# A fused attention and feed-forward kernel: weights loaded and split in three parts, a first batch with its own order, the tail's projection started early, and TensorE kept running before the first loads

### What does this kernel compute?

```python
h = layernorm(x)                                  # per batch, 256x256
q = h @ Wq.T + bq                                 # 256x1024
k = concat(side @ Wk.T + bk, ctx @ Wgk.T + bgk)   # 512x1024
v = concat(side @ Wv.T + bv, ctx @ Wgv.T + bgv)
att = softmax(where(mask, -inf, q.k / 8))         # the mask covers the 256 side keys
x = x + (att @ v) @ Wo.T + bo
t = e4m3(bf16(layernorm(x)) / s_in)               # fp8 values, fp32 sums
x = x + bf16((t @ e4m3(W_ffn / s_k)) * s_in * s_k) + bias
```

### Which lines change?

The five weights are loaded and split in three column parts each (heads 0-3, 4-7, 8-15), with a semaphore for each part; the loads are reordered, and parts 1 and 2 are split among the steps of batch 0. The prologue makes q, k0, k1 and the scores first and v1, v0 behind them. Batch 0 has a list of its own on every engine. TensorE multiplies the identity by itself 16 times before the first transposes and 8 times behind them, into a bank that nothing reads. In the last batch the first five of eight head pairs of the output projection are made inside the batch, pairs 5 and 6 after the last outputs, pair 7 at the end; the two tiles have a bank each. In the tail VectorE does what GpSimd did (scaling, bias, last sum), and the output is stored in two halves. The loop's lists are unchanged. The long lists of batch 0 are cut here.

```diff
-PROLOGUE = [("zt_next", 0), ("q", 0), ("k0", 0), ("v0", 0), ("k1", 0), ("v1", 0)]
+PROLOGUE = [("zt_next", 0), ("k0", 0), ("q", 0), ("k1", 0), ("v0", 0), ("v1", 0)]
...
+TAIL = [("xq_prev", 0), ("ff_prev", 0)]
+TAIL_BANK = (0, 2)
...
+        W_COLS = [slice(0, GW), slice(GW, 2 * GW), slice(2 * GW, H * DK)]
+        probs_flat = probs[:].rearrange("p a b c -> p (a b c)")
+        o_t_flat, wo_flat, y_flat = (w[:].rearrange("p a b -> p (a b)") for w in (o_t, wo_sb, y))
+        W_STAGE = {
+            ("q", 0): (probs_flat, 0),
+            ("k", 0): (probs_flat, 1),
+            ("gk", 0): (probs_flat, 2),
+            ("v", 0): (o_t_flat, 0),
+            ("gv", 0): (o_t_flat, 1),
+            ("k", 1): (wo_flat, 0),
+            ("gk", 1): (wo_flat, 1),
+            ("q", 1): (wo_flat, 2),
+            ("v", 1): (wo_flat, 3),
+            ("gv", 1): (y_flat, 0),
+            ("q", 2): (o_t_flat, 2),
+            ("k", 2): (wo_flat, 0),
+            ("gk", 2): (wo_flat, 2),
+            ("v", 2): (o_t_flat, 0),
+            ("gv", 2): (wo_flat, 0),
+        }
...
-            def load_weight(n):
-                before = names.index(n) - len(stages)
-                if before >= 0:
-                    sp.wait_ge(w_split, before + 1)
-                sp.dma_start(stage[n].rearrange("p (t n) -> p t n", t=DT),
-                             w_src[n].rearrange("(t p) n -> p t n", p=P)).then_inc(w_loaded[n], 16)
-
-            def load_const(dst, src):
-                sp.dma_start(dst, src).then_inc(consts_loaded, 16)
+            def load_weight(n, part):
+                src = w_src[n].rearrange("(t p) n -> p t n", p=P)
+                sp.dma_start(stage(n, part), src[:, :, W_COLS[part]]).then_inc(w_loaded[n][part], 16)
...
             load_x(0)
-            load_weight("q")
             load_side(0)
-            load_weight("k")
-            load_weight("gk")
+            load_weight("k", 0)
+            load_weight("gk", 0)
             load_ctx(0)
-            load_const(qk_bias[:, 0, :], bq)
-            load_const(qk_bias[:, 1, :], bk)
-            load_const(qk_bias[:, 2, :], bgk)
-            load_const(s_in_col, row(s_in, 1))
-            load_const(s_k_col, row(s_k, 1))
-            load_const(v_bias[:, 0, :], row(bv, H * DK))
-            load_const(v_bias[:, 1, :], row(bgv, H * DK))
+            load_weight("q", 0)
+            load_const(qk_bias[:, 0, :], bq, biases_loaded)
+            load_const(qk_bias[:, 1, :], bk, biases_loaded)
+            load_const(qk_bias[:, 2, :], bgk, biases_loaded)
+            load_const(s_in_col, row(s_in, 1), biases_loaded)
+            load_const(s_k_col, row(s_k, 1), biases_loaded)
             load_mask(0, 0)
-            load_const(bo_rows[:], row(bo, D))
-            load_const(fb_rows[:], row(ffn_bias, D))
-            load_const(xq[:].rearrange("p (t n) -> p t n", t=DT), ffn_w.rearrange("(t p) n -> p t n", p=P))
+            load_weight("v", 0)
+            load_weight("gv", 0)
+            load_const(v_bias[:, 0, :], row(bv, H * DK), v_bias_loaded)
+            load_const(v_bias[:, 1, :], row(bgv, H * DK), v_bias_loaded)
+            load_weight("k", 1)
+            load_weight("gk", 1)
+            load_weight("q", 1)
+            load_weight("q", 2)
+            load_weight("v", 1)
+            load_weight("gv", 1)
             load_mask(0, 1)
-            load_weight("v")
-            load_weight("gv")
-            sp.wait_ge(w_split, names.index("gk") + 1)
+            load_const(bo_rows[:], row(bo, D), rows_loaded)
+            load_const(fb_rows[:], row(ffn_bias, D), rows_loaded)
+            load_const(xq[:].rearrange("p (t n) -> p t n", t=DT), ffn_w.rearrange("(t p) n -> p t n", p=P), rows_loaded)
+            weight_split("k", 1)
+            weight_split("gk", 1)
+            load_weight("k", 2)
+            weight_split("q", 1)
+            weight_split("v", 1)
+            load_weight("gk", 2)
+            weight_split("v", 0)
+            weight_split("gv", 0)
+            load_weight("v", 2)
+            weight_split("k", 2)
+            load_weight("gv", 2)
+            weight_split("gk", 2)
+            weight_split("gv", 2)
...
-            store(B - 1)
-            sp.wait_ge(out_stored, 16 * B)
+            for t in range(QT):
+                wait_apart(sp, "sp", out_done, B + t)
+                sp.dma_start(out[B - 1, t * P:(t + 1) * P, :], y[:, t, :]).then_inc(out_stored, 16)
+            sp.wait_ge(out_stored, 16 * (B + 1))
...
             rstd_of(1, mv_x, var_x, rstd_x, 1)
-            c = Batch(-1, PROLOGUE)
-            split_rows(c, 0)
-            split_rows(c, 1)
-            pool.wait_ge(consts_done, 1)
-            for kind, n in PROLOGUE[2:]:
-                kv_hi_of(c, kind, n)
-                kv_lo_of(c, kind, n)
-            norm(c, H, 0)
-            norm(c, H, 1)
+            split_rows(p, 0)
+            split_rows(p, 1)
+            kv_hi_of(p, "k0", 0)
+            kv_lo_of(p, "k0", 0)
+            kv_hi_of(p, "k1", 0)
+            kv_lo_of(p, "k1", 0)
+            norm(p, H, 0)
+            norm(p, H, 1)
+            kv_hi_of(p, "v0", 0)
+            kv_hi_of(p, "v1", 0)
+            kv_lo_of(p, "v0", 0)
+            kv_lo_of(p, "v1", 0)
...
-            batch(Batch(0, FIRST))
...
-            rstd_of_y(c)
-            scale_quant_in(c)
-            add_ffn_bias(c)
-            finish(c)
+            rstd_of_y(Batch(B, TAIL))
...
+                if chunk_is_first(c, n):
+                    for w in W_NEEDED.get(kind, []):
+                        pe.wait_ge(w_split[w][min(n, 2)], 1)
...
+            def last_attended(c, t, pairs):
+
+                if not c.last:
+                    return
+                bank = TAIL_BANK[t]
+                pe.wait_ge(o_done, c.head(2 * pairs[-1] + 2))
+                if pairs[0] == 0:
+                    pe.wait_ge(min_done, 2 * c.head(H))
+                    pe.wait_ge(chunk_free[bank], Batch(B, TAIL).earlier(ALL_KINDS, bank))
+                tile = slice(t * P, (t + 1) * P)
+                for p in pairs:
+                    last = mm(ps_work[:, bank, 0:D], o_t[:, p, tile], wo_sb[:, p, :],
+                              start=(p == 0), stop=(p == H // 2 - 1))
+                if pairs[-1] == H // 2 - 1:
+                    last.then_inc(last_full, 1)
...
+            def keep_busy(times):
+
+                for _ in range(times):
+                    mm(ps_o[:, 1, 0:P], ident[:], ident[:], start=True, stop=True)
+
+            p, f = Batch(-1, PROLOGUE), Batch(0, FIRST)
             pe.wait_ge(ident_done, 1)
-            for kind, n in PROLOGUE:
-                if kind != "zt_next":
-                    pe.wait_ge(w_split, {"q": 1, "k0": 3, "k1": 3, "v0": 4, "v1": 5}[kind])
-                chunk(c, kind, n)
-            pe.wait_ge(consts_done, 1)
-            scores(c, H, 0, PROLOGUE[-1:] * 2)
-            scores(c, H, 1, PROLOGUE[-1:] * 2)
-            pe.wait_ge(wo_loaded, 16)
+            keep_busy(16)
+            chunk(p, "zt_next", 0)
+            keep_busy(8)
+            chunk(p, "q", 0)
+            chunk(p, "k0", 0)
+            chunk(p, "k1", 0)
+            scores(p, H, 0, after=(("k1", 0), ("k1", 0)))
+            scores(p, H, 1, after=(("k1", 0), ("k1", 0)))
+            chunk(p, "v1", 0, after=(H, 0))
+            chunk(p, "v0", 0, after=(H, 0))
+            scores(f, 2, 0, after=(None, None))
+            scores(f, 2, 1, after=(None, None))
+            transposes(f, 0, 0)
+            transposes(f, 0, 1)
+            chunk(f, "k0", 1, after=(2, 0))
+            chunk(f, "q", 1, after=(2, 1))
+            chunk(f, "k1", 1, after=(2, 1))
+            transposes(f, 1, 0)
+            transposes(f, 1, 1)
+            outputs(f, 0)
...
                 chunk(c, "k1", 0, after=(14, 1))
+                last_attended(c, 0, range(0, 5))
                 outputs(c, 12)
                 scores(c, 16, 0, after=(("k0", 0), ("v0", 0)))
                 scores(c, 16, 1, after=(("k1", 0), ("v1", 3)))
                 transposes(c, 14, 0)
                 transposes(c, 14, 1)
+                last_attended(c, 1, range(0, 5))
                 outputs(c, 13)
                 chunk(c, "v1", 0, after=(16, 0))
                 transposes(c, 15, 0)
                 transposes(c, 15, 1)
                 outputs(c, 14)
...
             outputs(c, -1)
-            for kind in PREV:
-                chunk(c, kind, 0)
+            for t in range(QT):
+                last_attended(Batch(B - 1, LAST), t, range(5, H // 2 - 1))
+            for t in range(QT):
+                last_attended(Batch(B - 1, LAST), t, range(H // 2 - 1, H // 2))
+            chunk(c, "xq_prev", 0)
+            chunk(c, "ff_prev", 0)
...
-            def weight_hi(n):
-
-                act.wait_ge(w_loaded[n], 16)
-                nc.scalar.activation(w_hi[n][:].rearrange("p t n -> p (t n)"), stage[n], ACT.Copy,
-                                     scale=W_SCALE.get(n, 1.0)).then_inc(w_hi_done, 1)
-
```

(256 more changed lines are left out.)

320 lines of the change are left out of this document (262 added, 58 removed).

### What does the profiler show before the change?

One profiled execution on the slowest core, in us unless ns is written; L12 is line 12 of the kernel. 1 busy time (PEld: TensorE's weight loads), 2 busy tenths in 40 slices (PEclk: granted clock), 3 DMA queues, 4 the chain that ended last, 5 costly groups with the idle time before them and its releaser, 6 DMA issues.

```text
span 2623.5 us, 67560 instructions
## 1 busy us (share of the span) xinstructions
PE 2572.5 (98%) x20352; PEld 2359.4 (90%) x20352; DVE 2139.7 (82%) x5329; ACT 1855.7 (71%) x4454; POOL 2060.9 (79%) x2503
## 2 busy tenths in 40 slices
PE   5999999999999999999999999999999999999996
PEld 4999999999999999999999999999999999999995
DVE  5888878888888888788888888887888888888885
ACT  4777677776777776777767777777776677777774
POOL 5787778877778887788777788877887787888774
PEclk9999999999999999999999999999999999999999
DMA  3001000001001010000010010100000100001100
GB/s 146 29 18 32 28 28 24 18 30 32 24 24 32 16 32 28 28 24 20 28 32 24 24 32 16 32 28 28 24 22 26 32 25 26 29 16 32 28 20 9
DMA packets 57247, 75.19 MB, mean 29 GB/s; under 512 B 4992, under 2 KB 39296, under 8 KB 57216
## 3 DMA queue, kind: packets, MB, share of 16 engines
q1 hardware_dynamic: 57216, 74.81, 9.2%
HBM read 66.40 MB, written 8.39 MB: 29 GB/s over the span
## 4 chain that ended last, share of the span: by engine, by line
PE 96%; DVE 1%; DMA 0%; issue 0%; ACT 0%; POOL 0%; SPq 0%; POOLq 0%; DVEq 0%; ACTq 0%
PE ps_work L614 34%; PE ps_o L734 19%; PE ps_pt L719 18%; PE ps_work L707 15%; PE ps_work L668 8%; PE ps_work L677 1%; PE ps_work L647 1%; DMA probs<-wv_t_dram 0%; DVE probs L1166 0%; PE ps_work L673 0%; DVE pt_lo L1177 0%; SPq L347 0%; ACT probs L897 0%; POOL probs L488 0%; DVE kv_out L1097 0%
## 5 line engine op out<-in xcount | busy, mean ns | idle before, releaser
L488 POOL TENSOR_SCALAR probs<-probs,recips 128x512 f32<-128x512 f32 x1024 | 711.8, 707 | 191.5 <-DVE recips L1173 191.2
L1177 DVE TENSOR_TENSOR pt_lo<-ps_pt,pt_hi 128x512 fp32r<-128x512 f32 x1024 | 671.7, 682 | 163.1 <-ACT pt_hi L904 158.7
L897 ACT ACTIVATE probs<-probs,neg_max 128x512 f32<-128x512 f32 x1024 | 734.5, 722 | 64.3 <-DVE neg_max L1166 62.4
L904 ACT CAST pt_hi<-ps_pt 128x512 fp32r<-128x512 f32 x1024 | 560.0, 591 | 298.6 <-PE ps_pt L719 287.4
L1166 DVE CUSTOM_DVE_ANT_1 probs<-ps_work,mask_sb 128x512 f32<-128x512 f32 x960 | 618.6, 683 | 71.0 <-PE ps_work L707 67.9
L719 PE MATMUL ps_pt<-ident,probs 128*128 128x128 f32 x4096 | 557.2, 275 | 6.8 <-POOL probs L488 3.4
L734 PE MATMUL ps_o<-pt_hi,v_hl 128*128 128x256 f32 x2048 | 536.9, 295 | 1.1 <-DVE pt_lo L1177 1.1
L719 PEld LDWEIGHTS ps_pt<-ident,probs 128*128 128x128 f32 x4096 | 455.8, 141 | 74.5 <-issue 52.8
L734 PE MATMUL ps_o<-pt_lo,v_hl 128*128 128x256 f32 x2048 | 507.9, 281 | 0.0
L734 PEld LDWEIGHTS ps_o<-pt_hi,v_hl 128*128 128x128 f32 x2048 | 386.5, 189 | 36.4 <-issue 34.7
L734 PEld LDWEIGHTS ps_o<-pt_lo,v_hl 128*128 128x128 f32 x2048 | 388.5, 190 | 0.0
(11 more groups left out here) (105 smaller groups left out, 5935.1 us busy)
## 6 DMA issues: line engine op xcount, KB each, us to landing
mask_sb<-mask_dram SPq DMA_DIRECT2D x128, 256.0 KB, 3.5
x_sb<-x_dram SPq DMA_DIRECT2D x32, 256.0 KB, 2.7
side_raw<-side_t_dram SPq DMA_DIRECT2D x32, 256.0 KB, 3.9
scr_b<-ctx_t_dram SPq DMA_DIRECT2D x32, 256.0 KB, 2.7
out_dram<-y SPq DMA_DIRECT2D x32, 256.0 KB, 2.1
probs<-wq_t_dram SPq DMA_DIRECT2D x1, 1024.0 KB, 5.1
o_t<-wk_t_dram SPq DMA_DIRECT2D x1, 1024.0 KB, 7.3
wo_sb<-wgk_t_dram SPq DMA_DIRECT2D x1, 1024.0 KB, 9.3
```

Of the source, the lines that this page charges most:

```text
L488: nc.gpsimd.tensor_scalar(p, p, recips[:, h % RING, t:t + 1], 1.0, ALU.mult, ALU.mult).then_inc(norm_done, 1)
L897: nc.scalar.activation(p, p, ACT.Exp, bias=neg_max[:, h % RING, t:t + 1], scale=-1.0, accum_out=sums[:, h % RING, t:t + 1]).then_inc(exp_d ...
L904: nc.scalar.copy(pt_hi[:, h % 2, 2 * k:2 * k + 2, :], ps_pt[:, k, :, :]).then_inc(pthi_done, 1)
L1177: V.tensor_tensor(pt_lo[:, h % 2, 2 * k:2 * k + 2, :], ps_pt[:, k, :, :], pt_hi[:, h % 2, 2 * k:2 * k + 2, :].bitcast(F32), ALU.subtract). ...
```

### What were the times without the change?

| what | value |
|---|---|
| profiled execution, its own time | 2625.27 us |
| its span | 2623.5 us |
| TensorE (PE) busy | 2572.5 us, 98% |
| VectorE (DVE) / ScalarE / GpSimd busy | 82% / 71% / 79% |
| PE busy in the first 60 us, six stretches of 10 us | 1.09, 4.95, 1.15, 8.34, 6.81, 8.64 us |
| PE busy in 2580 to 2590, 2590 to 2600, 2600 to 2610, 2610 to 2624 us | 7.77, 6.79, 6.25, 1.65 us |
| DVE splits a weight's lo part (128x2048) | 2.28 us, five of them |
| last steps: GpSimd adds the bias, then the sum | 1.29 us and 1.15 us |

### What did the forecast say?

The prediction took TensorE to bound the middle, so only its idle time at the two ends counted: 12.5 us at the start and about 6 at the end, in sum 18.5, giving 2606 us, between 2599 and 2614 in 8 of 10 cases.

### What happened to the run time?

The edit saved 0.7% of the run time.

The changed kernel takes 2607.96 us (median of 6 runs, 2606.48 to 2608.88) and the kernel before 2627.19 us in the same comparison (6 runs, 2624.47 to 2627.59). The ratio is 0.993, with a 95% interval of 0.9919 to 0.9942. The runs of before spread over 3 us.

A forecast was written before the change was run, and what follows sets the result against it.

The forecast's parts named there:

- 12.5 at the start: Start of the kernel: first scores 18.3 us sooner, against 2.9 us for v chunks and 3 us of stalls, give 12.5 us.
- What bounds the time: Whole kernel: TensorE bounds the middle, busy 39.71 of 40 us, so only its idle time at the two ends counts.
- The first scores near 20 us: Start: with thirds of the weights and v behind the scores, first scores near 20 us instead of 38.30, gaining 18.3 us.
- The two v chunks for 2.9 us: Start, behind the first scores: two v chunks still to be made, 1.44 us each once the clock is up, costing 2.9 us.
- The products of the identity: Start: they should lift the clock early, q products every 0.12 us instead of 0.21, included in the 20 us.
- 3 us of stalls in batch 0 from the late splits: Batch 0: some 6 us of weight splits move in, where VectorE already works 38.09 of 40 us; stalls cost 3 us.
- The way to end slower: Batch 0: new lists lock VectorE and ScalarE behind late weight parts, costing 25 us more, time 2632 us; slower 0.02.
- Smaller loads ahead: Start: TensorE waits for whole weights; with thirds, q, k0 and k1 need only 256 KB each of q, k and gk.
- The end for 6 us: Tail: fewer pairs after the last outputs save about 6 us, sums and scaling 1.7, minus 2; say 6 us left.
- The 20 products moved into the last batch: Last batch: these cost up to 4.7 us, about half hidden in idle time there, so minus 2.

### Why was the prediction right, and which of its terms were off?

The prediction was 2606 us, within 2599 to 2614, a gain of 18.5 us made of 12.5 at the start and 6 at the end. Measured were 2607.96 us and a ratio of 0.993 (0.9919 to 0.9942). The profiled spans differ by 16.4 us: 9.5 at the start and 7.2 at the end, with 0.3 lost in the loop.

**The main cause.** TensorE is busy nearly all of the loop and was idle at the two ends, and the change removes idle time at both. Ahead of the first store that the loop makes (at 203.02 us before and 193.54 after) TensorE did no useful work for 29.33 us before and for 21.05 us after (13.51 us idle and 7.54 us of products of the identity), 8.3 us less. That store comes 9.5 us sooner; the other 1.2 us are the remainder. An estimate from products at the slow clock comes near it: 46 projection products were 0.21 us apart in place of 0.12 before and 24 after, 2.0 us less, while five pairs of score products took 0.2 us longer each, 1.0 us more. The long wait of before is gone: TensorE waited 8.85 us for the v weight, whose load, issued at 12.43 us, landed at 25.40 us and whose two splits of the whole took 1.92 and 2.30 us more. In the changed kernel only the 256 KB of each weight that the first four heads need go ahead, and most of the rest is split among batch 0's steps. At the end, two runs of output projection of 3.73 and 3.71 us in the last chain became one of 2.17 us. With the tail changed alone the kernel took 2618.66 us against 2625.98, 7.3 us less, so that share is shown by itself.

**What bounds the time: right.** The prediction took TensorE's idle time at the two ends as all that counts. The loop kept its length, 2322.5 us before and 2322.8 after between its first and last store, so only the ends counted.

**The first scores near 20 us: 2 us too early.** The 20 us were put down without a sum. The scores came at 22.0 us in place of 38.3, so 16.3 us were gained and not 18.3. ScalarE works its list in order, and the list puts the splits of three second parts ahead of the copy of the first keys. It stood idle 2.30 us for a load until 16.90 us, while the keys' product had been complete since about 15.2. With that copy first, and VectorE's first mins ahead of splits they don't need, the first scores came at 18.5 us, the first store 5.7 us sooner, and the kernel took 2604.34 us.

**The two v chunks for 2.9 us: the term that was most off.** These 24 products took 5.5 us, from 26.36 to 31.9 us, as they ran at half speed: the granted clock between 25 and 30 us is 0.50, the lower level of 1.2 GHz. TensorE had been idle for 4.6 us ahead of the scores before the clock fell. The prediction took the higher level for granted, "once the clock is up", though the first 12 v products of the kernel before took 2.94 us in place of 1.44. The Trainium skill, page "TensorE: Matmul & The Clock Gate", section "What's actually happening", says that the throttled clock is the default and that activity releases it. The traces agree: the first q products come one each 0.21 us without products of the identity ahead of them and one each 0.12 us with them (the granted clock reads 1.00 at that place in both, so the spacing has to tell).

**The products of the identity: raised the clock as forecast, and gave no time.** Without them the kernel took 2608.25 us, against 2607.96. They make q and the first keys fast, but the scores wait for ScalarE and GpSimd either way (they start at 21.68 us without and 22.02 with the products), and behind that wait the clock is low again.

**3 us of stalls in batch 0 from the late splits: 1.3 us, for a reason that the prediction didn't name.** From the first scores to the first store batch 0 takes 171.5 us where it took 164.7. Of the 6.8 us given back, 5.5 are the v chunks, which leaves 1.3 as the balance of what the late splits cost and what batch 0's own lists save. That it is so little hangs on these lists: with the late splits put into the common lists the first scores came as soon, at 21.95 us, but the first store at 199.22, so 5.7 of the 9.5 us were lost and the kernel took 2614.58 us. The same balance is then about 7 us, part of it again a low clock. The way to end slower that the prediction named, lists that lock the engines, is thus real, but smaller than its 25 us.

**Smaller loads ahead, as a cause: in part, and not measured by itself.** The prediction started from whole weights of which only 256 KB each are needed. With 2 MB more loaded ahead of the first products the first scores came 3.0 us later. The first store came only 0.8 us later and the kernel took 2610.36 us, but 2.4 us of the difference are the clock's: the 24 v products were fast there (3.1 us in place of 5.5). With v put ahead of the scores again the first store stayed (193.62 against 193.54 us), so once the loads are small that order is no part of the gain. What is shown of the start's 9.5 us is that they need batch 0's own lists, without which 5.7 are lost. How the rest divides between smaller loads and smaller splits is open: whole weights with everything else as in the changed kernel were not tried, and the constants too were changed with the rest. Before, they shared one semaphore, and ScalarE copied q only at 22.53 us, after 8.50 us of waiting for constants; now the biases have a semaphore of their own, and q is copied at 13.76. In the chain of before the load of the v weight ended later than that, so this wait did not set the time there, but with smaller loads it could have.

**The end for 6 us: 7.2 us.** From the end of the last outputs to the end of the span it took 25.6 us and takes 17.1, 8.4 us less where 7.7 was forecast. The 20 products moved into the last batch stand in its chain as two runs of 2.16 us, and cost 1.2 us in all where 2 was forecast.

**The sum.** The prediction's own terms give 12.4 us at the start and 5.7 at the end, 18.1 in sum; rounding upward made 18.5 of it (and 2606 and 25 give 2631 us for its slower case, not 2632). The start was 3 us less than forecast: 2.0 us from the first scores and 2.6 from the v chunks, less 1.7 from the stalls. The end was 1.2 us more, and the two partly cancel. The 19.2 us between the two medians hold about 3 us of difference between runs of the same kernel (2624.47 to 2627.59 before), so the closeness to 18.5 is partly luck.

### What carries over to other kernels?

When a kernel prepares whole operands ahead of its first batch, prepare what the first products need and put the rest among the first batch's steps, but give that batch a list of its own: with the common lists more than half of the gain at the start was lost (5.7 of 9.5 us). In an in-order list look for each step that waits for a late load and ask what ready step stands behind it; here one such place cost 5.7 us at the first store. Products that only raise the clock were worth nothing here, with a wait of 4.6 us behind the work that they made fast: clear such a wait first, and measure with and without.

### What did the runs show of the hardware that was not expected?

**The low clock moves from place to place, and can hide what a change does.** The run without products of the identity had slow q and key products and fast v products, the changed kernel the reverse, and the two take the same time within 0.3 us. With 2 MB more ahead the v products were fast too, which hid 2.4 of the 3.0 us that the bytes cost. In the kernel that copies the first keys first no stretch between 10 us and the end of batch 0 shows a lower clock (its q and v products are 0.12 us apart), and its four runs lie within 0.24 us (2604.2 to 2604.44), where those of every other kernel spread over 1.3 us or more. That the clock makes the spread was not tested.

**VectorE and GpSimd slow each other at the start.** The changed kernel's timeline, VectorE's and GpSimd's rows:

```profile
8.53 1.27 POOL L512 TENSOR_TENSOR kv_lo<-scr_b,kv_hi 128x512 fp32r<-128x512 f32 x1
...
8.68 1.67 DVE L1555 SCALAR_TENSOR_TENSOR wq_lo<-probs,wq_hi 128x512 fp32r<-128x512 f32 x1 [0.72 <-ACT wq_hi L1167]
...
10.27 0.68 DVE L1555 SCALAR_TENSOR_TENSOR wgk_lo<-probs,wgk_hi 128x512 fp32r<-128x512 f32 x1
...
20.34 1.58 POOL L542 TENSOR_TENSOR k_lo<-kv_out,k_hi 128x512 fp32r<-128x512 f32 x1
...
20.72 1.75 DVE L1555 SCALAR_TENSOR_TENSOR wk_lo<-wo_sb,wk_hi 128x512 fp32r<-128x512 f32 x1
```

The same split of 128x512 takes VectorE 0.68 us alone and 1.67 and 1.75 us beside a GpSimd instruction, and GpSimd's k_lo takes 1.58 us there and 1.29 elsewhere. GpSimd's kv_lo, 1.27 us in the changed kernel, took 3.17 us in the kernel before, beside VectorE's splits of whole weights:

```profile
14.68 3.17 POOL L452 TENSOR_TENSOR kv_lo<-scr_b,kv_hi 128x512 fp32r<-128x512 f32 x1
```

So the 2.28 us that the table ahead gives for the split of a whole weight is its time alone; the five took between 2.28 and 3.00 us. The Trainium skill, page "SBUF — State Buffer", section "Who interferes with whom", says that these two engines share a port pair, held by one of them as an exclusive lock. The times agree with that: 1.67 us is the split's 0.68 and the 1.12 us that were left of GpSimd's instruction, less 0.13, and 1.75 us is 0.68 and 1.20, less 0.13.
